# Second expert block: routing, row grouping and result return moved onto three token classes

### What does this kernel compute?

```python
x = x + 0.5 * _L0_ffn_ref(_layernorm(x), gate_w, gate_up_proj, down_proj)
x = x + _L0_attn_ref(_layernorm(x), w_qkv, w_out)
x = x + 0.5 * _L0_ffn_ref(_layernorm(x), gate_w, gate_up_proj, down_proj)

def _L0_ffn_ref(hidden_states, gate_w, gate_up_proj, down_proj):
    ...
    p = jax.nn.sigmoid(x @ gate_w.T)
    p = p / jnp.sum(p, axis=-1, keepdims=True)
    w, idx = jax.lax.top_k(p, 2)
    w = w / jnp.sum(w, axis=-1, keepdims=True)
    combine = jnp.sum(jax.nn.one_hot(idx, 16) * w[..., None], axis=1)
    gu = jnp.einsum('th,ehf->etf', x, gate_up_proj)
    gate, up = jnp.split(gu, 2, axis=-1)
    y = jnp.einsum('eti,eih->eth', silu(gate) * up, down_proj)
    return jnp.einsum('eth,te->th', y, combine)
```

### What was edited?

The second expert block gets code of its own. Its tokens form three classes (token tiles 0 to 15, 16 to 27, 28 to 31). The normalising, gate logits and ranking of the first 28 token tiles become steps of the attention pipeline. The row list and the gather are gone: GpSimd writes each normalised row, with the number of the place its result goes to beside it, straight into its two slots in DRAM (an indirect scatter), and expert tiles are loaded with plain DMAs. After the expert, GpSimd scatters each result tile to rows ordered by token, which plain DMAs load for the blend. The expert tiles run in the order: 24 of classes 0 and 1, then 16 mixed ones, then the rest. The results of the first six expert tiles are scattered ahead of the rows of the last class. The first expert block stores rows of 264 words in place of 256 and writes the spare words on VectorE.

```diff
+    CUT = (0, 16, 28, NT)
+    CLASSES = len(CUT) - 1
+    WIDE = [CUT[a + 1] - CUT[a] for a in range(CLASSES)]
+    CLASS = [slice(CUT[a], CUT[a + 1]) for a in range(CLASSES)]
+    SHARED_T = NE_T - E
+    SURE_0 = (CUT[1] * P * TOPK - E * (P - 1)) // P
+    SURE_1 = (CUT[2] * P * TOPK - E * (P - 1) - E * P) // P // RING * RING
+    ORDER = list(range(SURE_1)) + list(range(SHARED_T, NE_T)) + list(range(SURE_1, SHARED_T))
+    DONE_0 = CUT[1] * TOPK + E
+    DONE_1 = CUT[2] * TOPK + E
+    W = H + 8
+    PLACES_X = 12
+    PLACES_Y = 16
+    DUMP = TOPK * WIDE[2] * P
+    ID_0 = [DUMP + (NE_T + TOPK * WIDE[1]) * P, DUMP + NE_T * P, 0]
...
+        PE_TURN = [(-1, SCORE, 3), (-2, PASSED, 0), (-2, T, 5), (-2, T, 6), (-1, SCORE, 4), (-2, PV, 0), (-1, SCORE, 5), (-3, XT, 0), (-2, T, 7),
+                   (-2, COUNT, 1), (-2, T, 8), (-1, SCORE, 6), (-2, T, 9), (-1, SCORE, 7), (-2, PV, 1), (-3, LOGIT, 0), (-2, T, 10), (-2, T, 11),
+                   (-1, SCORE, 8), (0, COUNT, 0), (-1, SCORE, 9), (-2, PV, 2), (0, V, 0), (-2, PV, 3), (-1, SCORE, 10), (1, NORM, 0),
...
+        ACT_TURN = [(12, MID_Q, 0), (12, HI_K, 0), (10, ROW_L, 0), (10, T, 0), (10, T, 1), (9, XN, 0), (10, T, 2), (10, T, 3), (10, ROW_L, 1), (10, T, 4),
+                    (10, T, 5), (10, T, 6), (9, XC, 0), (10, PV, 0), (10, T, 7), (10, T, 8), (10, ROW_L, 2), (10, PV, 1), (9, LC, 0), (10, T, 9), (10, T, 10),
+                    (10, T, 11), (10, PV, 2), (12, CC, 0), (12, MID_K, 0), (10, PV, 3), (9, SIG, 0), (12, V, 0), (13, NORM, 0), (10, ROW_L, 3), (11, MAX, 0),
+                    (13, HI_Q, 0), (10, TR, 0), (10, TR, 1), (10, ROW_L, 4)]
...
+        POOL_TURN = [(8, FETCH, 2), (4, SCATTER, 0), (3, MASK, 10), (3, MASK, 11), (8, FETCH, 3), (4, SCATTER, 1), (7, ROOT, 0), (3, ROOT_L, 0), (9, FETCH, 0),
+                     (4, SCATTER, 2), (4, MASK, 1), (4, MASK, 2), (4, SCATTER, 3), (4, MASK, 4), (4, MASK, 5), (9, FETCH, 1), (4, SCATTER, 4),
+                     (4, MASK, 7), (4, MASK, 8)]
...
+        def root_l(pool, b):
+
+            ts = slice(2 * b, 2 * b + 2)
+            pool.wait_ge(l["agg_ready"], b + 1)
+            nc.gpsimd.tensor_tensor(rstd[:, ts], var[:, ts], minus_half[:, 0:2], ALU.pow).then_inc(l["root_step"], 1)
+            pool.wait_ge(l["root_step"], b + 1)
+            nc.gpsimd.tensor_tensor(offset[:, ts], mean[:, ts], rstd[:, ts], ALU.mult).then_inc(l["root_ready"], 1)
+
+        def write_ids(t):
+
+            return nc.gpsimd.tensor_copy(row_places[t][:, :, H:H + 1].bitcast(U32), ids[:, t, :].unsqueeze(2)).then_inc(l["ids_ready"], 1)
+
+        def scatter(t, signal):
+
+            a = sum(t >= c for c in CUT[1:-1])
+            target = grouped[0:(NE_T - (0, SURE_0, SURE_1)[a]) * P, :]
+            for k in range(TOPK):
+                nc.gpsimd.indirect_dma_start(target, bass.IndirectOffsetOnAxis(slot[:, t, k:k + 1], 0), row_places[t][:, k, :], None)\
+                    .then_inc(signal, 16)
+
+        def scatter_first(pool):
+
+            t = scattered_first[0]
+            if t >= CUT[1]:
+                return
+            scattered_first[0] += 1
+            if t == 0:
+                pool.wait_ge(const_step, 7 + CLASSES)
+                pool.wait_ge(l["slots_ready"], 1)
+            pool.wait_ge(l["row_ready"], t + 1)
+            write_ids(t)
+            pool.wait_ge(l["ids_ready"], t + 1)
+            scatter(t, at[f"gathered{t % RING}"])
...
+                elif kind == XT:
+                    after(pe, l["xn_ready"], 2 * b + 2)
+                    after(pe, at["left_ready"], 2 * min(b + 4, B))
+                    for u in range(2):
+                        for c in range(HC):
+                            last = nc.tensor.transpose(bankA[:, c * S + u * P:c * S + (u + 1) * P],
+                                                       xn[:, u, c * P:(c + 1) * P], ident[:, :])
+                    last.then_inc(l["xn_transposed"], 1)
+                elif kind == LOGIT:
+                    after(pe, l["xnT_ready"], b + 1)
+                    for u in range(2):
+                        for c in range(HC):
+                            last = nc.tensor.matmul(bankA[:, u * E:(u + 1) * E], xnT_l[:, c * S + u * P:c * S + (u + 1) * P], gwT[:, c, 0:E],
+                                                    start=(c == 0), stop=(c == HC - 1))
+                    last.then_inc(l["logits_done"], 1)
...
+        def make_row(act):
+
+            t = rows_made[0]
+            rows_made[0] += 1
+            act.wait_ge(l["root_ready"], t // 2 + 1)
+            if RING <= t < CUT[1]:
+                act.wait_ge(at[f"gathered{t % RING}"], landed_rows(t - RING))
+            elif t == 0:
+                act.wait_ge(at["mixed"], NT)
+            elif t == CUT[1]:
+                act.wait_ge(at["stacked_q"], 16 * SLOTS * B)
+                act.wait_ge(at["stacked_k"], 16 * SLOTS * B)
+                act.wait_ge(at["low_ready"], 2 * B)
+                act.wait_ge(at["qk_done"], 2 * B)
+                act.wait_ge(at["scoreT_done"], 3 * G * (B - 2))
+            elif t == CUT[1] + 7:
+                act.wait_ge(at["pv_done"], G * B)
+            elif t == CUT[1] + 11:
+                act.wait_ge(at["o_transposed"], 2 * B)
+            elif t >= CUT[2]:
+                act.wait_ge(at[f"gathered{t % RING}"], landed_rows(CUT[1] - RING + t % RING))
+            nc.scalar.activation(row_places[t][:, :, 0:H], x_sb[:, t, :].unsqueeze(1).broadcast_to([P, TOPK, H]), ACT.Identity,
+                                 scale=rstd[:, t:t + 1], bias=offset[:, t:t + 1]).then_inc(l["row_ready"], 1)
+
+        ROWS_AT = {(B - 1, 0): 1, (B - 1, 1): 3, (B - 1, 2): 3, (B - 1, 3): 6, (B - 1, 4): 1}
+
+        def make_rows(act, n, b):
+
+            for _ in range(ROWS_AT.get((b, n), 1 if (SCATTER_FROM - 1, 1) <= (b, n) < (B - 1, 0) else 0)):
+                make_row(act)
+            assert b < B - 1 or n < 4 or rows_made[0] == CUT[2]
...
+        def logistic(act, a):
+
+            act.wait_ge(l["logits_ready"], CUT[a + 1] // 2)
+            nc.scalar.preload_act_table(ACT.Sigmoid)
+            nc.scalar.activation(prob[:, CLASS[a], :], prob[:, CLASS[a], :], ACT.Sigmoid).then_inc(l["prob_ready"], 1)
...
+                if kind == XN:
+                    after(act, l["root_ready"], b + 1)
+                    after(act, l["xn_transposed"], b)
+                    for u in range(2):
+                        t = 2 * b + u
+                        nc.scalar.activation(xn[:, u, :], x_sb[:, t, :], ACT.Identity, scale=rstd[:, t:t + 1], bias=offset[:, t:t + 1])\
+                            .then_inc(l["xn_ready"], 1)
+                elif kind == XC:
+                    after(act, l["xn_transposed"], b + 1)
+                    after(act, l["logits_done"], b)
+                    nc.scalar.copy(xnT_l, bankA[:, :]).then_inc(l["xnT_ready"], 1)
+                elif kind == LC:
+                    after(act, l["logits_done"], b + 1)
+                    nc.scalar.copy(prob[:, 2 * b:2 * b + 2, :].rearrange("p t e -> p (t e)"), bankA[:, 0:2 * E]).then_inc(l["logits_ready"], 1)
...
+        def route(dve, a):
+
+            ts, wide, tb = CLASS[a], WIDE[a], table[a]
+            dve.wait_ge(l["prob_ready"], a + 1)
+            ranked = prob[:, ts, :]
+            for j in range(TOPK):
+                yield from chain(dve, nc.vector.tensor_reduce(top[j][:, ts], ranked, AX.X, ALU.max))
+                yield from chain(dve, nc.vector.tensor_tensor(tb.eq, ranked, over_e(top[j], ts), ALU.is_equal))
+                yield from chain(dve, nc.vector.tensor_tensor(tb.cand, tb.eq, rev[:, :].unsqueeze(1).broadcast_to([P, wide, E]), ALU.mult))
...
+        BLEND_FROM, PASSED_AT, EXPERTS_AT = 61, 8, 14
+        blended_by = [j for j in range(BLEND_FROM, NE_T) if j % RING]
+        AHEAD = PLACES_X - 2
+
+        def last_sync(sp):
+
+            def load(j):
+
+                p = j % PLACES_X
+                if j == 0:
+                    sp.wait_ge(at["scoreT_done"], 3 * G * B)
+                    for r in range(RING):
+                        sp.wait_ge(at[f"gathered{r}"], landed_rows(CUT[1] - RING + r))
+                elif j == SURE_0:
+                    sp.wait_ge(scattered[0], 16 * TOPK * WIDE[1])
+                elif j == SURE_1:
+                    sp.wait_ge(scattered[1], 16 * TOPK * WIDE[2])
+                if j >= PLACES_X:
+                    sp.wait_ge(l["xe_transposed"], j - PLACES_X + 1)
+                    sp.wait_ge(l["idx_ready"], j - PLACES_X + 1)
+                sp.dma_start(xl[p], grouped[(NE_T - 1 - ORDER[j]) * P:(NE_T - ORDER[j]) * P, :]).then_inc(xl_loaded[p], 16)
+
+            def store(t):
+
+                sp.wait_ge(l["x_done"], t + 1)
+                sp.dma_start(out_tiles[:, t, :], x_sb[:, t, :]).then_inc(stored, 16)
+
+            def load_results(t):
+
+                a = sum(t >= c for c in CUT[1:-1])
+                if t == CUT[a]:
+                    for r in range(PLACES_Y):
```

(152 more changed lines are left out.)

765 lines of the change are left out of this document (501 added, 264 removed).

### Where does the old version spend its time?

How to read it: one execution, slowest core, us unless ns; L and a number is a source line. 1 busy time by engine, 2 the same in 40 slices (tenths; PEclk the granted TensorE clock), 3 DMA queues, 4 the chain that set the end, 5 groups by cost and what they waited for, 6 DMA issues and landing times.

```text
span 859.0 us, 17931 instructions
## 1 busy us (share of the span) xinstructions
PE 664.0 (77%) x5502; PEld 534.4 (62%) x5503; DVE 520.3 (61%) x1407; ACT 402.1 (47%) x962; POOL 397.7 (46%) x466
## 2 busy tenths in 40 slices
PE   2648999888589999999999998764553999876400
PEld 1438899777367777777777776443342899766300
DVE  7887543335688888888888876378511344244343
ACT  2534666554155555656565654571111666443100
POOL 4134556664455444445554322403375554346274
PEclk9859999999999999999999999985665999889655
DMA  7873555555644434444333330051243557334454
GB/s 245 283 244 105 160 163 164 155 140 140 167 137 130 119 113 114 124 129 115 113 112 112 102 100 27 3 197 43 68 117 98 149 158 152 108 103 136 133 183 122
DMA packets 94160, 113.48 MB, mean 132 GB/s; under 512 B 11648, under 2 KB 84624, under 8 KB 94096
## 3 DMA queue, kind: packets, MB, share of 16 engines
q1 hardware_dynamic: 80240, 74.87, 27.5%
q0 software_dynamic: 13824, 37.77, 17.9%
q10 hardware_dynamic: 32, 0.02, 0.0%
HBM read 49.30 MB, written 33.55 MB: 96 GB/s over the span
## 4 chain that ended last, share of the span: by engine, by line
PE 64%; DVE 12%; issue 7%; another core or an unknown queue 6%; DMA 3%; ACT 3%; POOL 2%; SPq 1%; DVEq 1%; ACTq 0%; POOLq 0%
PE bank L872 17%; PE bank L879 8%; PE bank L474 6%; PE bank L415 5%; PE bank L435 5%; PE bank L460 5%; PE bank L863 4%; PE bank L494 3%; PE bank L422 3%; PE bank L438 3%; POOL shared L710 2%; PE bank L482 1%; DVE stats L1058 1%; PE bank L841 1%
## 5 line engine op out<-in xcount | busy, mean ns | idle before, releaser
L872 PE MATMUL bank<-xeT,shared 128*128 128x128 f32 x1280 | 182.1, 288 | 22.8 <-issue 13.6
L699 POOL DMA_INDIRECT spare<-normed,source x128 | 122.9, 960 | 137.9 <-PE bank L863 56.6
L872 PEld LDWEIGHTS bank<-xeT,shared 128*128 128x128 f32 x1280 | 166.8, 203 | 27.3 <-issue 27.2
L1138 DVE TENSOR_TENSOR hid<-bank,silu 128x128 f32<-128x128 f32 x160 | 46.5, 291 | 182.9 <-ACT silu L992 123.6
L365 POOL TENSOR_SCALAR_AFFINE_SELECT pr<-pr 128x512 f32<-128x512 f32 x128 | 81.0, 655 | 156.1 <-ACT pr L532 155.2
L589 DVE TENSOR_REDUCE mx<-bank 128x2 f32<-128x512 f32 (+1 forms) x192 | 127.9, 686 | 27.0 <-PE bank L438 21.8
L879 PE MATMUL bank<-wd_sb,hid 128*128 x320 | 105.4, 413 | 39.9 <-issue 25.9
L532 ACT ACTIVATE pr<-bank 128x512 f32<-128x512 f32 x192 | 102.8, 609 | 32.1 <-PE bank L460 19.6
L1002 ACT COPY shared<-wgu_sb 128x512 f32 x160 | 97.9, 613 | 25.4 <-DVE eid L1159 16.6
L992 ACT ACTIVATE silu<-bank 128x128 f32<-128x128 f32 x160 | 44.6, 279 | 126.5 <-PE bank L872 77.5
L710 POOL DMA_INDIRECT shared<-grouped_out,slot x64 | 62.3, 974 | 64.7 <-DVE x_sb L1312 24.2
(11 more groups left out here) (175 smaller groups left out, 1046.4 us busy)
## 6 DMA issues: line engine op xcount, KB each, us to landing
grouped_out<-shared SPq DMA_DIRECT2D x160, 128.0 KB
shared<-parts SPq DMA_DIRECT2D x154, 128.0 KB
spare<-parts SPq DMA_DIRECT2D x70, 128.0 KB
normed<-shared SPq DMA_DIRECT2D x16, 512.0 KB, 3.8
wgu_sb<-_L_ffn_gate_up_proj_dram SPq DMA_DIRECT2D x8, 512.0 KB, 8.7
out_dram<-x_sb SPq DMA_DIRECT2D x16, 256.0 KB
x_sb<-in_L_attn_x_dram SPq DMA_DIRECT2D x3, 1024.0 KB, 10.1
wd_sb<-in_L_ffn_down_proj_dram SPq DMA_DIRECT2D x4, 512.0 KB, 8.9
```

What stands on the lines that cost most here:

```text
L699: nc.gpsimd.indirect_dma_start(xe[f][r], None, normed, bass.IndirectOffsetOnAxis(source[:, j:j + 1], 0)).then_inc(arrival(f, r), 16)
L872: last = nc.tensor.matmul(bank[2 + u][:, h * P:(h + 1) * P], wgu_tile[u][:, c, h * I:(h + 1) * I], xeT[:, u, c, :], start=(c == 0), stop=( ...
```

### How fast was the old version?

| what | value |
|---|---|
| time, median of three runs | 861.12 us (857.96 to 863.83) |
| time of the profiled execution | 860.77 us |
| span of the profiled execution | 859.0 us |
| TensorE matmul busy | 664.0 us, 77% of the span |
| VectorE busy | 520.3 us, 61% |
| ScalarE busy | 402.1 us, 47% |
| GpSimd busy | 397.7 us, 46% |
| mean granted TensorE clock | 0.892 |

### What was predicted before the run?

TensorE was taken to bound attention, GpSimd's indirect DMA issues the second block: attention ends near 557 + 50 = 607 us, 10 + 141 us bring the last return near 758 us, blends 29 and store 3 give 790 us, range 755 to 835.

### Faster or slower?

The kernel now needs 2.0% more time.

The changed kernel takes 876.97 us (median of 10 runs, 874.61 to 881.68), the kernel before 860.25 us (10 runs). The ratio is 1.0205, 95% interval 1.0173 to 1.0237: slower by about 2%. The forecast was 790 us with a range of 755 to 835 us. The profiled execution spans 879.6 us, 20.6 us more than before. Programs here have a second, slower state: medians are of all executions of a kernel, ratios of those in the faster state alone, so the two can differ by a microsecond or two.

A forecast was written before the change was run, and what follows sets the result against it.

The forecast's parts named there:

- 10 us for waits in attention: In attention: steps in fixed turns that wait on the shared bank were given 10 us in all.
- 50 us to attention: In attention: added work and waits together, moving its end from 557 us to near 607 us.
- 40 us for TensorE's new work: In attention: transposes and gate passes moved there add about 2.5 us a batch, 40 us in all.
- four transposes and eight gate passes: TensorE's added steps per attention batch: transposes of 278 ns, gate passes estimated at 0.2 us each, about 2.5 us together.
- 112 GpSimd issues of 1.26 us: Behind attention: 24 + 8 scatters and 80 returns on GpSimd take 141 us and set the second block's pace.
- 10 us before them: Behind attention: 10 us pass until GpSimd's first scatter; the last return then lands near 758 us.
- 12 x 1.54: Second block: expert tiles follow each other every 1.54 us where nothing holds them, 80 in 124 us.
- 29 us of blends: Tail, behind the last return: seventeen token tiles still to blend, about 1.7 us each with plain loads.
- 3 us for the last store: Tail: the final store behind the blends takes 3 us, ending the kernel at 790 us.
- the way to slower: In attention: fixed turns with round trips cost 5.5 us a batch more, 88 us, giving 878 us; slower by over 1%: 0.10.

### Why was the prediction wrong?

**The main cause of the outcome: one wait of GpSimd in a fixed order.** The change put the root of the second expert block's row statistics (the step that turns a row's variance into its scale) into GpSimd's order of steps in attention, ahead of the masks. GpSimd stood there for 10.07 us a batch, until VectorE had the statistics of the rows just projected. TensorE then idled 2.5 us a batch behind it, and in many batches its clock fell after the pause. Two runs show it from both sides: with the root put behind the first masks (and the steps that need it put later to match) the changed kernel took 836.1 us against 868.4 us for the kernel before on the same chip, a ratio of 0.9645 where the change has 1.0205; and the kernel before with that wait added (and VectorE's row statistics taken where the change takes them) took 905.6 us against 868.4 us. With the root in the later place the change is 3.5% faster than the kernel before; 0.9645 x 860 = 830 us, an estimate, would lie inside the forecast range and still 40 us above the forecast itself. The Trainium skill, "PSUM — Partial Sum Buffer", section "Engine vs sequencer instructions", says that the queues of ScalarE, VectorE and GpSimd are strictly first in, first out. The trace agrees: a mask whose exponentials had ended at 348.0 us began at 351.2 us, behind the root and a gather.

**The step that failed: 10 us for waits in attention.** The prediction added 50 us to attention: 40 us for TensorE's new work and "10 us for turns that wait on the shared bank", some 0.6 us a batch. Its sum had no term for the steps given to VectorE, ScalarE and GpSimd, nor for the clock. From the first to the last projection (busy time of TensorE's matmuls behind the length; before, after, and with the root moved):

```profile
263.00:553.70 290.70, 281.86 (x2731) 210.39 (x2729) 229.63 (x537) 167.44 (x360) 131.44 (x173) 0.99 0.36 103
268.14:670.53 402.39, 338.01 (x2916) 245.69 (x2914) 265.58 (x676) 220.47 (x454) 175.96 (x261) 0.91 0.31 87
269.87:622.76 352.89, 319.44 (x2901) 234.04 (x2914) 263.99 (x676) 217.35 (x454) 173.41 (x259) 0.95 0.35 99
```

TensorE idled 64.4 us in the changed kernel and 8.8 us before: 55.5 us of waits where the prediction had 10. Busy time grew by 56 us, of which the added work is an estimated 25 us (15 batches of 1.65 us, below); the other 31 us go, by the same estimate, with the fall of the mean clock from 0.99 to 0.91. The regular pauses came from GpSimd's order of steps and not from the bank. GpSimd had time to spare: it is idle 8 us a batch in the kernel before too, but there it waits for the very exponentials that its masks need. The added step waited for something later.

**The added TensorE work was overestimated.** The prediction put four transposes and eight gate passes at 2.5 us a batch. At full clock TensorE is busy 21.45 us a batch with them (root moved) and 19.8 us without: 1.65 us. The groups of the changed kernel over four batches (busy us, mean ns), part of it at the lower clock, give 1.9 us a batch:

```profile
L582 PE MATMUL bank<-gwT,act_rows 128*128 128x16 f32 x32 | 4.3, 265 | 0.0
L575 PE MATMUL bank<-ident,xn 128*128 128x128 f32 x16 | 3.3, 346 | 0.0
```

**The clock was left out.** The sum took attention at the clock of before. In the changed kernel with the normalising later and two scatters ahead of the root, two batches have a pause of 2.4 us at the same place, and the clock falls behind one of them:

```profile
343.03:368.56 25.53, 23.08 (x204) 17.07 (x203) 17.42 (x43) 13.44 (x29) 10.35 (x15) 0.93 0.34 95
394.02:417.95 23.93, 21.48 (x204) 16.28 (x203) 17.54 (x43) 13.53 (x29) 10.54 (x15) 1.00 0.38 102
```

So a fall to 1.2 GHz behind the pause cost another 1.6 us there, and 1.5 to 2.0 us in the changed kernel's batches of 25.4 to 25.9 us. The Trainium skill, "TensorE: Matmul & The Clock Gate", section "Part 1: The HAM clock gate", knows these two levels, 1.2 and 2.4 GHz, and lets activity decide between them. Here the same pause sometimes brought the lower one and sometimes did not.

**Where attention's 111.7 us are.** 49.5 us went with the root: 31 us of idle time and 19 us of slower clock, by the rows above. The other 62 us stay when the root is moved: about 1.65 us of work and 0.65 us of idle time a batch, 35 us over 15 batches; and the rest in five single batches. Some 18 us of that are in the last three, which take 25 to 26 us there and 18.0, 18.7 and 14.7 us in the kernel before. In two of them scatters stand between the exponentials and the masks, and TensorE waits 3.6 and 4.6 us for masks; the very last has few such waits but a mean clock of 0.64. Moving two of the five scatters of such a batch ahead of the root, in a kernel that already had the normalising later, brought these three batches from 83.9 to 74.7 us and the kernel from 860.65 to 855.68 us. What holds up the eighth and the twelfth batch (4.4 and 5.6 us) was not tried.

**The second block was 28 us longer than forecast, and GpSimd did not set its pace.** Forecast were 151 us from the end of attention to the last return (the write of an expert tile's results), by 112 GpSimd issues of 1.26 us and 10 us before them; from the last projection at 673.7 us to the last matmul at 852.5 us it was 179 us, and the last return was issued 2 us behind that. GpSimd was waiting for results there, 44.0 us in all. The first expert tile's matmuls began at 689.5 us, the thirteenth's at 735.1 us: 45.5 us instead of 12 x 1.54 = 18.5 us. The chain of waits of after shows the holes, put down to a queue that the profile does not tell:

```profile
689.53 2.06 PE bank L1196 x8
692.40 4.07 another core or an unknown queue
696.87 8.72 another core or an unknown queue
706.38 1.22 PE bank L1208 x2
...
728.31 4.54 another core or an unknown queue
```

What these are stays open and was not tried; the second block of the kernel before has holes of the same kind. From 734 us on the tiles run nearly without a gap (TensorE busy 111.2 of 118 us), at 1.7 us a tile. So TensorE's tiles, behind a late start, set this stage.

**The tail was nearly right.** Forecast were 29 us of blends and 3 us for the last store in place of 52 us; it is 27.1 us from the last matmul. The 1.7 us that the prediction put for the blend of one token tile stand on no row; the last 17 blends took 22.7 us from the first start to the last, 1.4 us each.

**The warning was there.** The prediction named, as the way to slower, steps in fixed turns with round trips "through one shared bank and through GpSimd", priced the result at 878 us, and gave slower one chance in ten. The way through GpSimd was right. That 878 us is within 1 us of the measured time is luck: it put all 88 us above the forecast into attention. What came above the forecast was some 67 us there (its end near 674 us in place of 607 us), 28 us in the second block and 5 us less in the tail. With the profile of before, the check was possible: statistics cannot be ready before the projection that ends the batch, and GpSimd's first mask begins 2 us behind that projection's end (347.6 us, where the projection ends at 345.4 us). In the changed kernel the statistics alone took 2.9 us from that point (346.1 to 348.9 us).

### What carries over to other kernels?

Before a step goes into the fixed order of an engine, set down when its input is ready in the pipeline's period and which steps stand behind it; the engine's share of busy time says nothing about that. When a wait is moved out of the way and as much idle time turns up elsewhere (here 2.46 us behind ScalarE, then 2.40 us behind the masks), look for what stands ahead of both. Adding the suspected wait to the fast kernel is a cheap test: it needs almost none of the rest of a large change.

### What did the runs show of the hardware that was not expected?

Pauses of 1.9 to 2.5 us in an otherwise unbroken stream of matmuls brought the granted clock of some batches from 1.00 to a mean of 0.93 and left others, with pauses as long, at 1.00. GpSimd's indirect scatters to DRAM kept it busy as long as its gathers: a 128-row scatter took 0.97 us on average (the returns; 0.98 us for the rows), a gather 0.96 to 1.08 us by line.
